# Attention sandwich and FFN on eight cores: one order of work in all second FFN layers, and the last block's first layer as seven block products

**Profiler page.** The page is one execution under the profiler, slowest core; times in us unless marked ns, Lnnn a source line. Parts: engine busy times, 40 slices in busy tenths (PEclk is TensorE's granted clock), DMA queues, the critical chain, the costliest instruction groups (busy, mean ns, idle before and its releaser), DMA issues.

```text
span 1055.4 us, 16845 instructions; the slowest of 8 cores (1045.9 to 1055.4 us)
## 1 busy us (share of the span) xinstructions
PE 1012.3 (96%) x5761; PEld 564.9 (54%) x5800; DVE 738.2 (70%) x832; ACT 402.0 (38%) x581; POOL 260.0 (25%) x428
## 2 busy tenths in 40 slices
PE   3999999999999999999999999997999899999996
PEld 2566666666664444444444444435864487444443
DVE  3747556756665889889889898567867687745444
ACT  4735454545444453332333334013641254124301
POOL 5332232322211354142322010332023211320011
PEclk9999999999999999999999999988999999999999
DMA  9598999976755679998985489464126403531002
GB/s 213 136 193 144 117 126 150 128 122 99 163 97 111 152 182 178 237 188 194 199 212 127 163 274 289 117 166 152 42 75 176 129 22 94 156 110 41 1 21 100
DMA packets 105331, 147.64 MB, mean 140 GB/s; under 512 B 47960, under 2 KB 64344, under 8 KB 105248
## 3 DMA queue, kind: packets, MB, share of 16 engines
q1 hardware_dynamic: 41408, 96.74, 29.3%
q0 software_dynamic: 21600, 39.33, 25.9%
q10 hardware_dynamic: 42240, 10.49, 7.5%
HBM read 150.12 MB, written 25.26 MB: 166 GB/s over the span
## 4 chain that ended last, share of the span: by engine, by line
PE 71%; DVE 9%; DMA 7%; issue 5%; POOL 4%; ACT 3%; SPq 0%; POOLq 0%; DVEq 0%; ACTq 0%
PE G L968 49%; PE Fp L1168 8%; PE Fp L1022 5%; DMA S<-w 2%; DMA S<-an_d 2%; DVE w2t L1410 1%; PE Fp L1053 1%; DMA y2T<-y2T 1%; PE G L947 1%; DVE bnb L1267 1%; DMA S<-xo 1%; DVE bnb L1268 1%; POOL chs L721 1%; DMA xs<-xin 1%; DVE Fp L1422 1%
## 5 line engine op out<-in xcount | busy, mean ns | idle before, releaser
L968 PE MATMUL G<-y1A,wb 128*128 128x352 bf16 (+1 forms) x1680 | 250.0, 312 | 0.0
L968 PE MATMUL G<-y1B,wb 128*128 128x512 bf16 x1097 | 241.8, 379 | 1.4 <-ACT gb L1889 0.2
L968 PEld LDWEIGHTS G<-y1A,wb 128*128 128x128 bf16 x1680 | 164.3, 98 | 85.5
L1323 DVE TENSOR_TENSOR gb<-gb,v 128x2048 f32<-128x2048 f32 x60 | 137.5, 2291 | 98.4 <-ACT gb L1887 70.1
L968 PEld LDWEIGHTS G<-y1B,wb 128*128 128x128 bf16 x1120 | 109.4, 98 | 130.8 <-issue 0.9
L1053 PE MATMUL Fp<-w2t,h 128*128 128x512 bf16 x768 | 169.2, 383 | 4.8 <-DVE S L1437 4.3
L1332 DVE TENSOR_TENSOR acc<-acc,gb 128x1024 f32<-128x1024 f32 (+1 forms) x120 | 149.8, 1248 | 17.0 <-DVE gb L1323 5.9
L749 POOL DMA_DIRECT2D wb<-wg x140 | 77.0, 551 | 281.8 <-PE G L968 257.2
L1889 ACT ACTIVATE gb<-G 128x1024 f32<-128x1024 f32 x72 | 73.8, 1025 | 156.0 <-PE G L968 151.3
L1053 PEld LDWEIGHTS Fp<-w2t,h 128*128 128x128 bf16 x768 | 75.4, 99 | 97.7 <-issue 9.8
L1022 PE MATMUL Fp<-y2T,w1t 128*128 128x512 bf16 x500 | 110.9, 379 | 0.6
(11 more groups left out here) (160 smaller groups left out, 1068.9 us busy)
## 6 DMA issues: line engine op xcount, KB each, us to landing
wb<-wg POOLq DMA_DIRECT2D x140, 256.0 KB, 6.6
HX<-w SPq DMA_DIRECT2D x19, 512.0 KB, 6.7
xs<-xin SPq DMA_DIRECT2D x17, 512.0 KB, 6.4
R<-w SPq DMA_DIRECT2D x17, 512.0 KB, 9.6
an_d<-an SPq DMA_DIRECT2D x16, 512.0 KB, 7.9
S<-xo SPq DMA_DIRECT2D x16, 512.0 KB, 4.1
S<-an_d SPq DMA_DIRECT2D x16, 512.0 KB, 6.6
x_d<-S SPq DMA_DIRECT2D x16, 512.0 KB, 3.5
```

The lines of the kernel that those rows point to most:

```text
L968: t = e.matmul(G[g % 2][:, b * 512:b * 512 + n], wt[:, ko * 128:(ko + 1) * 128], src[:, ko * w + c:ko * w + c + n], start=(ko == 0), stop= ...
L1323: t = e.tensor_tensor(gp, gp, _ap(vv, 32 - s, [[WB, 128], [2 * s, 2], [1, 1024]]), MUL)
```

**Starting point.**

- time, median of 3 runs: 1113.37 us (1057.34 to 1117.67)
- time of the profiled execution: 1057.02 us
- its span, slowest core (core 2): 1055.4 us
- spans of the eight cores: 1045.9 to 1055.4 us
- busy: TensorE, VectorE, ScalarE, GpSimd: 96%, 70%, 38%, 25% of the span

**Computes.**

```python
x = x + layernorm(attn(layernorm(x)))     # attn: value and 9 sigmoid gates, shifted values summed, layernorm
x = x + layernorm(ffn(layernorm(x)))

def ffn(x, W1, b1, W2, b2, scale):        # D = 1024, H = 4096
    m1, m2 = ...                          # low-rank terms from 16 tokens, folded into the weights by the kernel
    h = gelu(x @ W1.T + scale * (x @ m1.T) + b1)
    return h @ W2.T + scale * (h @ m2.T) + b2
```

**Change tried.** The orders of VectorE, GpSimd, ScalarE and SyncE in the second layer of block 0, which were written out by hand, are replaced by the loop that blocks 1 and 2 had. In that loop `step_e(j + 3)` now stands ahead of `out_add`, `y2(j)` of tokens 5, 9 and 13 is written into the buffer of a residual (`XO`, with a semaphore of its own, `s_yj`) and, for 9 and 13, ahead of the last gelus of the block products, and loads are issued in another order. Block 3's first layer becomes `hidden_quads(3)`, with `first_sums(3)` and `y2_sums(3)` ahead of it. The sums of weights and of `h` for block 3's second layer, which were formed beside `hidden(3, ...)`, are cut into smaller pieces (`w2_sum`, `h_sum`): six of the 32 stand beside the block products, 26 after them, and one group of weight sums goes to `w2t` in place. The 16 product groups of that layer keep their sizes and change their order.

```diff
...
@@ -388,8 +391,10 @@
 
         def y2_bf(j):
 
-            if j < 6:
+            if j < 5:
                 return Sb[ca_of(j)]
+            if j % 4 == 1:
+                return XO[:, 0:512].bitcast(BF16)
             i = j - 1
             return y2T[(i // 4 + 1) % 2][:, i % 4 * 1024:(i % 4 + 1) * 1024]
 
...
@@ -655,49 +660,34 @@
             for i in range(21, 32):
                 load_w2(i)
             load_ca(5)
-            load_xr(0)
-            load_xr(1)
+            load_cx(5)
+            load_ca(6)
             e.wait_ge(s_rb, 4)
             e.dma_start(S[0][:, :], _ap(b2_d, 0, [[0, 128], [1, D]])).then_inc(s_b2, 16)
-            load_ca(6)
-            load_cx(5)
...
-            for b in (1, 2):
+            load_xr(0)
+            for b in range(3):
                 i = 4 * b + 4
-                load_xr(4 * b)
-                store_out(4 * b - 1)
-                store_x1(i)
-                load_xr(4 * b + 1)
-                load_cx(i + 1)
-                load_ca(i + 2)
+                if b:
+                    load_xr(4 * b)
+                    store_out(4 * b - 1)
+                    load_cx(i)
+                    load_ca(i + 1)
+                    store_x1(i)
+                    load_cx(i + 1)
+                    load_ca(i + 2)
                 store_x1(i + 1)
                 load_cx(i + 2)
                 load_ca(i + 3)
+                load_xr(4 * b + 1)
                 store_x1(i + 2)
                 store_out(4 * b)
                 load_cx(i + 3)
-                if b == 1:
+                if b < 2:
                     load_ca(i + 4)
                 load_xr(4 * b + 2)
                 store_x1(i + 3)
                 store_out(4 * b + 1)
                 load_xr(4 * b + 3)
-                if b == 1:
-                    load_cx(i + 4)
-                    load_ca(i + 5)
                 store_out(4 * b + 2)
...
@@ -1230,25 +1215,22 @@
                         product7(b, t)
 
             for b in range(4):
-                if b in (1, 2):
+                if b:
                     hidden_quads(b)
-                if b == 3:
-                    for mg in range(32):
-                        hidden(b, mg)
                 if b < 3:
                     for sub in range(4):
                         output(b, sub, 0)
                         output(b, sub, 1)
             e.wait_ge(s_res, 12)
             prod1(0)
+            prod1(1)
             prod5(0)
+            prod2(0, (0, 1, 2, 3))
             prod6(0)
-            prod2(0, (0, 1, 2, 3))
+            prod5(1)
             prod7(0)
             prod3(0, bank(4), 0, 2)
             prod4(0)
-            prod1(1)
-            prod5(1)
             prod6(1)
...
+            def w2_sum(n, oq, rh):
...
+                def w(off):
+                    return _ap(w2t, off + oq * 8192 + rh * 4096, [[32 * D, 128], [2048, 2], [1, D]])
+
+                def tt(m):
+                    return _ap(w1t, m * 8192 + oq * 4096 + rh * 2048, [[32 * D, 128], [D, 2], [1, D]])
+                if n == 0:
+                    t = e.tensor_tensor(tt(0), w(b12), w(b11), SUB)
+                elif n == 1:
+                    t = e.tensor_tensor(tt(1), w(b22), tt(0), SUB)
+                elif n == 2:
+                    t = e.tensor_tensor(w(b12), w(b22), w(b12), SUB)
+                else:
+                    t = e.tensor_tensor(tt(3), w(b21), tt(1), SUB)
+                t.then_inc(s_tw, 1)
+
+            def h_sum(k, hj):
+                if k == 1:
...
+                if k == 1:
+                    t = e.tensor_tensor(ss(sx1), hh(0, ROW2), hh(1, ROW2), ADD)
+                elif k == 2:
+                    t = e.tensor_tensor(ss(sx2), ss(sx1), hh(0, ROW1), SUB)
+                elif k == 3:
+                    t = e.tensor_tensor(hh(0, ROW2), hh(0, ROW1), hh(0, ROW2), SUB)
+                else:
+                    t = e.tensor_tensor(ss(sx4), hh(1, ROW1), ss(sx2), SUB)
+                t.then_inc(s_sx, 1)
+
+            def beside_quads(t):
+
+                if 3 <= t <= 6:
+                    w2_sum(0, (t - 3) // 2, (t - 3) % 2)
+                if t == 7:
+                    h_sum(1, 0)
+                    h_sum(1, 1)
...
-            for b in (1, 2):
+            for b in range(4):
                 j = 4 * b + 5
...
+                if b:
+                    out_stats(4 * b - 1)
+                    quad_sum(b, 1, 1)
+                    quad_z(b, 0)
+                    quad_sum(b, 1, 2)
+                    out_add(4 * b - 1)
+                    for t in range(1, 8):
+                        quad_v(b, t - 1)
+                        quad_sum(b, t, 3)
+                        if b == 3:
+                            beside_quads(t)
+                        elif t == 1:
+                            step_a(j)
+                        elif t in (2, 3):
+                            step_b(j, t - 2)
+                        elif t == 4:
+                            step_c(j)
+                        elif t == 5:
+                            step_d(j)
+                        elif t == 6:
+                            step_e(j)
+                        elif t == 7:
+                            step_a(j + 1)
+                        quad_sum(b, t, 4)
+                        quad_z(b, t)
+                        if t < 7:
+                            quad_sum(b, t + 1, 1)
+                            quad_sum(b, t + 1, 2)
+                    quad_v(b, 7)
+                    if b == 3:
+                        break
+                else:
+                    step_a(j + 1)
                 step_b(j + 1)
                 step_c(j + 1)
...
@@ -1651,62 +1654,66 @@
                 step_c(j + 3)
                 out_stats(4 * b + 1)
                 step_d(j + 3)
+                step_e(j + 3)
                 out_add(4 * b + 1)
-                step_e(j + 3)
-                if b == 1:
-                    first_sums(2)
+                first_sums(b + 1)
                 out_stats(4 * b + 2)
-                if b == 1:
-                    y2_sums(2)
+                y2_sums(b + 1)
                 out_add(4 * b + 2)
-            out_stats(11)
-            out_add(11)
-            t_block(0)
-            s_block(0)
-            t_block(1)
-            s_block(1)
-            t_block(2)
-            s_block(2)
-            s_block(3)
-            t_block(3)
...
+            for hj in (2, 3):
+                h_sum(1, hj)
+            for oq in range(2):
+                for rh in range(2):
+                    w2_sum(1, oq, rh)
+            for k in (2, 3):
+                for hj in range(4):
+                    h_sum(k, hj)
+            for oq in range(2):
+                for rh in range(2):
+                    w2_sum(2, oq, rh)
+
+            e.wait_ge(s_pp, PP[6, 0])
...
             e.tensor_tensor(bank(4), vs[0][:, :], bank(5), ADD).then_inc(s_fk, 1)
-            e.wait_ge(s_pp, 4)
+            for hj in range(4):
+                h_sum(4, hj)
+            w2_sum(3, 0, 0)
+            w2_sum(3, 0, 1)
+            e.wait_ge(s_pp, PP[7, 0])
+            e.tensor_tensor(bank(6), vs[0][:, :], bank(5), ADD).then_inc(s_fk, 1)
+            w2_sum(3, 1, 0)
+            w2_sum(3, 1, 1)
...
-            for b in (1, 2):
-                for t in range(9):
...
+            for b in range(4):
                 j = 4 * b + 5
-                y2(j)
+                if b:
+                    for t in range(9):
+                        if t < 8:
...
+                            out_norm(4 * b - 1)
+                        else:
+                            quad_gelu(b, t - 1, 0)
+                            quad_gelu(b, t - 1, 1)
+                        if t == 7 and b < 3:
+                            y2(j)
+                if b == 3:
+                    break
                 y2_turn(j)
                 y2(j + 1)
                 y2_turn(j + 1)
...
```

More of the change, by code:

```diff
@@ L107, in yt @@
 def yt(j):
-    return 16 * ((j + 1) // 2)
+    return 16 * len([k for k in range(1, j + 1) if k % 2 == j % 2 and k not in (5, 9, 13)])
 F = fill_table()
@@ L135, in quad_order @@
     at = {}
-    for b in (1, 2):
+    for b in (1, 2, 3):
         for t in range(9):
@@ L157 @@
 PQ = quad_order()
+PP = {p: n + 1 for n, p in enumerate([(1, 0), (1, 1), (5, 0), (2, 0), (6, 0), (5, 1), (7, 0), (3, 0), (4, 0), (6, 1),
+                                      (2, 1, 0), (7, 1), (2, 1), (4, 1), (3, 1, 0), (3, 1)])}
 SQ = sum_order()
@@ L285, in build_nc @@
         s_qp = sem("s_qp")
+        s_yj = sem("s_yj")
         s_qs = sem("s_qs")
@@ L322, in build_nc @@
         tpu = at("tpu", 192512, [128, 2 * D], U16)
-        sx1 = at("sx1", 163840, [128, 4096], BF16)
+        sx1 = at("sx1", 192512, [128, 2048], BF16)
         sx2 = at("sx2", 180224, [128, 4096], BF16)
@@ L491, in load_cx @@
                     e.wait_ge(s_y2, p + 2)
-                elif i == 5:
-                    e.wait_ge(s_yt[1], yt(5))
-                elif i > 5:
+                elif i > 4:
```

(168 more changed lines are left out.)

28 lines of the change are left out of this document (removed).

**Outcome.** Faster: a run takes 1.4% less time than it did.

| | before | after |
|---|---|---|
| undisturbed times, us | 1053.72, 1057.34 | 1039.72, 1040.24, 1040.37, 1040.90 |
| ratio | | 0.9856, 95% interval 0.9825 to 0.9886 |
| profiled execution, us | 1057.02 | 1040.37 |
| span of its slowest core, us | 1055.4 (core 2) | 1038.8 (core 1) |
| spans of its eight cores, us | 1045.9 to 1055.4 | 1032.2 to 1038.8 |

The kernel became 1.4% faster: within 2%, and clear of the uncertainty.

What follows compares the result with a forecast made beforehand. TensorE was taken to bound the FFN, by its matmuls and the waits ahead of them. Core 2's span was to go 1055 - 20 = 1035 us, core 1's to 1035; with 1.6 us beside the span, 1038 us, range 1028 to 1050.

Steps and rivals of the forecast that it cites:

- the waits for `out_add` go: Block 0's second layer: waits for `out_add` vanish; with the `y2` waits, about 17 us back on core 2, 8 on core 1.
- The edges: Ahead of the block products: waits for `y2` vanish as `step_e` and `y2` come earlier; counted within the same 17 us.
- The block products: Stages of 448 half-column matmuls: 48.3 us each, plus about 2.5 us of waits for banks that `out_add` frees.
- Block 3: Its first layer goes from 55.3 us to 48.3 + 2.5 + 1 for the last gelus: 3 us less.
- The last products and the tail: End of block 3: matmuls unchanged, the 26 sums stay just ahead of them, nothing counted; 1.6 us beside the span.
- The danger named for the other side: VectorE's list behind the quads falls behind, block 2's output waits, TensorE's clock drops: 1062 us; slower by over 2%: 0.05.

**Why the prediction held its range and overstated the gain.**

**The main cause.** The kernel became faster because TensorE no longer waits at the edges between a second layer and the block products that follow, and because block 3's first layer, now block products too, has fewer columns to multiply. With the hand-written lists put back in block 0 the kernel took 1047.4 us for 1040.3, with block 3's first layer as plain matmuls 1044.9, and with `step_e` and the last `y2` of the next tokens' preparation late again and two loads beside that `y2`'s transpose 1047.4. These gains overlap (the first and the third share block 0's edge) and don't add up. On the slowest core the span fell by 16.6 us, from 1055.4 to 1038.8: 8.5 in the two stages of block products that were there before (56.0 and 55.3 to 51.3 and 51.5), 4.6 in block 3's first layer (55.2 to 50.6 us), 3.0 in block 0's second layer (64.6 to 61.6), and 0.7 in the other second layers (the stages are read to 0.1 us). Block 0's second layer differs from core to core, 57.5 to 64.6 us before and 56.5 to 61.6 after, so its share depends on which cores are compared. What the new buffer of `y2` is worth by itself no run shows.

**The time.** 1038 us was forecast, in a range of 1028 to 1050, with the largest chance, 0.55, on a change within 2%. 1040.3 was measured, 1.4% less than before. The gain was overstated: 20 us of span on the slowest core for the 16.6 that came. That it came so near is in part luck: block 0's second layer took 6.3 us more than forecast, and the three stages of block products, each shorter than forecast, hid some 3 us of that.

**The step that failed: the waits for `out_add` go.** `out_add` is the residual addition of a finished block; it frees the accumulator that a later group of the second layer writes. The prediction expected these waits to go, and so let block 0's second layer run at the pace of its matmuls, 55.3 us. On the slowest core it still takes 61.6 us. The changed kernel shows why on that core, first on VectorE (the last piece of W2, then `out_add(1)`) and then on TensorE (start us, us):

```profile
656.28 1.28 DVE L1392 SCALAR_TENSOR_TENSOR w2t<-Fp,oddT,an 128x1024 bf16<-128x1024 f32 x1 [1.55 <-DMA an<-w]
...
699.88 1.22 DVE L1419 TENSOR_TENSOR xr<-xr,Fp 128x1024 f32<-128x1024 f32 x1 [1.47 <-ACT Fp L1966]
...
701.24 5.28 PE L1032 MATMUL Fp<-w2t,h 128*128 128x512 bf16 x12 [3.33 <-DVE xr L1419]
```

In blocks 1 and 2 VectorE has done part of the next tokens during the block products. In block 0 it comes straight from the last piece of W2, which landed late, and the same order then needs 43.6 us (699.88 - 656.28, with its own waits for the other engines) until `out_add(1)`; after 192 of its 256 matmuls the second layer wants that accumulator, 41.6 us after the layer began at 656.3. So the list that suits blocks 1 and 2 ends 3.3 us too late in block 0. The same holds on the other cores: `out_add(1)` begins 43.6 to 44.2 us after the last piece of W2, which VectorE starts between 2.8 us before the layer and 0.4 us after its start, and the wait goes with that, from 1.1 to 3.5 us. The early `step_e` is not to blame: in the run with `step_e` behind `out_add(1)` again, the slowest core still waited 3.4 us, as VectorE then stood idle for 3.17 us ahead of `out_add(1)`. The wait has a second price: the granted clock fell (from, length, busy, clock, DMA share, GB/s; the slowest core, then core 3):

```profile
699.00:701.00 2.00, 0.00 (x0) 0.80 0.01 4
701.00:703.00 2.00, 1.76 (x5) 0.50 0.53 188
703.00:705.00 2.00, 2.00 (x6) 0.50 0.91 205
705.00:710.00 5.00, 5.00 (x20) 0.80 0.34 105
...
699.00:701.00 2.00, 0.00 (x0) 1.00 0.27 107
701.00:703.00 2.00, 1.11 (x6) 1.00 0.18 72
703.00:705.00 2.00, 2.00 (x11) 1.00 1.00 270
```

After its wait the slowest core runs at 0.50, 1.2 GHz of 2.4, and does 5 or 6 matmuls in 2 us for 11: of the 6.3 us lost in that layer (61.6 for 55.3) 3.3 are the wait, and the other 3.0 go with the half clock. Core 3 waited 3.48 us without a fall and lost 3.9 in the layer (59.2 us). With `out_add(1)` and the steps that it needs moved ahead in the lists of VectorE and GpSimd, in block 0 alone, the layer took 55.2 to 55.3 us on all cores and no matmul was slow, so the whole term is this wait. The kernel then took 1035.7 us, 4.6 less and not 6.3, as block 1's products became 0.4 to 1.7 us longer.

**The edges: right, for half of the reason.** The prediction expected the waits for `y2` and its transpose, ahead of the block products, to go because `step_e` and `y2` are done earlier. They went. But undone alone these moves cost 1.4 us only; the loads that the change took away from beside the last transpose (7.1 us to land with them, 3.0 without) are the other half. With both undone VectorE stood idle for 6.0 us until the transpose had landed, and for 1.9 with `y2` alone late. Either keeps the edge nearly free, without both it is lost, at 7.1 us in all. The prediction read that the loads were moved, but priced nothing for what ran beside them. The Trainium skill, in "Trainium Kernel Development and Optimization", section Key Constraints, says that DMAs issued from different queues run on the same 16 DMA engines and interleave; the two landing times of this transpose agree.

**The block products: right within 1 us, by terms that miss both ways.** 48.3 us of matmuls, 2.5 of waits and some 1 us for the gelus at the seam were forecast for each stage; 51.3 to 51.6 were measured in blocks 1 and 2. The matmuls take more: a tile of 56 goes in 6.14 us (743.53 to 749.67), 0.1096 us each and 49.1 us for 448, since half the columns cost a little more than half of 0.216 us. The Trainium skill, in "TensorE: Matmul & The Clock Gate", section "Wait — 56ns, not 53.3ns?", gives N / 2.4 GHz plus about 2.5 ns for warm matmuls back to back, N being the columns; by an estimate from it, 109.2 ns for 256 columns, the rate of these tiles agrees. The rest takes less: the waits in block 1 are 1.3 us by the timeline (0.25, 0.39, 0.17 and 0.53), and 2.0 with what is lost around them, as the first 104 matmuls take 13.35 us (717.90 to 731.25) for 11.4 at that rate; the last tile loses 0.2.

**Block 3: undersized.** 3 us less were forecast (the sum behind it, 55.3 - 51.8, gives 3.5) and 4.6 came, as its first layer took 50.6 us: its waits are 0.8 us, and the last products begin without one, as the gelus of the last tile, for which 1 us was counted, run beside them.

**The last products and the tail: right.** 26 sums of weights and of `h` moved behind the block products, and the products still ran without a gap, 48.6 us before and after. The danger named for the other side, VectorE falling behind there or in block 2's second layer, did not come: that layer took 55.2 us.

**What to carry to other kernels.**

An order of work that is good in the steady state is not good in the first round if an engine enters that round later: take the length of its list from its own start to the item that frees a buffer, and set it against when the consumer wants the buffer. Two moves that each give the same edge some slack show little when undone one at a time; undo them together before calling either harmless. Of a small wait on a core that sets the end, look at the clock after it too, for here nearly half of the loss stood there.

**What the runs showed of the hardware.**

A transpose by DMA of 128x1024 bf16 landed 3.0 us after issue when nearly alone and 7.1 us when two loads of 512 KB were issued beside it. TensorE's clock does not fall after every wait of the same length: in one execution, waits of 3.33 and 3.48 us were followed by 1.2 GHz on cores 1 and 4, and one of 3.48 us by no fall on core 3.
